# Q, K and V projections and the rounding of the feed-forward weights, woven into the attention loop

## The chip, the cores and the metric

One Trainium2 chip, 8 cores. Each core runs the same program on one batch element; nothing is exchanged. The metric is the device time of the slowest core in microseconds. In code and profile PE is TensorE (PEld its weight loads), DVE VectorE, ACT ScalarE, POOL GpSimd, SP SyncE; a trailing q marks an engine's DMA queue.

## The reference

Per batch element (2048 tokens, 1024 channels, 16 heads of 64, hidden size 4096):

```python
xn = _layernorm(x)
q, k, v = xn @ wq.T + bq, xn @ wk.T + bk, xn @ wv.T + bv
attn = softmax(where(key_mask, q k^T * Dh**-0.5, -inf))
a = (attn @ v) @ wo.T + bo
h = bit_linear(xn, w1)          # activations rounded to 8 bits, weights to -1, 0, 1
h = silu(depthwise_conv1d(h, conv_w, conv_b))
f = bit_linear(h, w2)
out = x + a + f
```

`weight_quant` divides each of w1 and w2 by its mean absolute value, rounds, and clips to -1..1.

## The kernel before

The program is written engine by engine, with semaphores placed by hand; every engine executes its instructions in the order written. Its stages follow each other:

1. Layernorm and transposes give `xnT` (bf16, for Q, K, V) and `xqT` (8 bit values, for the feed-forward part). ACT sums the absolute values of w1 and w2 meanwhile (64 chunks of 128x1024).
2. Q and K projection (`p2_tensor`, L473): 64 blocks of 8 matmuls of 512 columns, one PSUM bank each out of three; DVE adds the bias into `qT` and `kT` (L518). In the same stage the 64 weight chunks come in a second time: ACT multiplies and adds a large constant (L386), subtracts it again (L392), DVE clips to -1..1 (L507, `wclip`), and SP stores the chunk to HBM (L415). DVE's order is one evacuation of a Q or K block, then one `wclip`, so the two streams advance in step. ACT issues the load of a chunk (`qdma2`, L376) between its activations.
3. V projection (L489, bias matmul L494): 64 blocks of 8 matmuls of 256 columns and one of a single row; DVE copies to `v_sb` (L531).
4. Attention (`p3_tensor`): 8 head pairs x 4 query blocks = 32 tiles of 16 key blocks, 512 iterations j. An iteration computes the scores of two heads (L592, L595, on two halves of the array's rows), then the product with V of the iteration before (L562, L566, `emit_ctx(j - 1)`), and ACT computes exp of the scores (L617). The scores of j wait for exp of j-2 (two score buffers). At the end of a tile DVE copies the sums out of PSUM (L631, L633, L635), PE spreads the denominators over the partitions (L576, L578), and DVE inverts and multiplies (L638, L640). The scores of the next tile's first key block are issued ahead of this, those of the second after it.
5. The output projection (L672, L675), then the feed-forward part with the rounded weights.

`qT`, `kT` and `v_sb` lie in SBUF whole (all heads) through stages 2 to 4.

Of the kernel before, what the change touches and what calls it, by code (L numbers as in the profile page):

```python
# [9 lines left out]
F32 = mybir.dt.float32  # L10
# [23 lines left out]
def _build():  # L34
# [61 lines left out]
    g_bvb = nc.sbuf_tensor("bvb", [1, 1024], BF16); bvb = g_bvb.__enter__()  # L96

# [282 lines left out]
    def wq_scalar(s):  # L380
        s.wait_ge(sem("wmv"), WSC)
        qdma2(0, s); qdma2(1, s); qdma2(2, s); qdma2(3, s)
        for ch in range(NW):
            scl = sw1c if ch < W1CH else sw2c
            s.wait_ge(sem(f"ql{ch % 4}"), 16 * (ch // 4 + 1))
            s.activation(out=wf[:, (ch % 4) * 1024:(ch % 4 + 1) * 1024],  # L386
                         in_=wf[:, (ch % 4) * 1024:(ch % 4 + 1) * 1024],
                         func=AF.Identity,
                         bias=meff[:, 0:1], scale=scl[:, 0:1]).then_inc(sem("wqs"), 1)
            inc("wqs")  # L390
            s.wait_ge(sem("wqs"), val("wqs"))
            s.activation(out=wf[:, (ch % 4) * 1024:(ch % 4 + 1) * 1024],  # L392
                         in_=wf[:, (ch % 4) * 1024:(ch % 4 + 1) * 1024],
                         func=AF.Identity,
                         bias=meffneg[:, 0:1]).then_inc(sem("wqs"), 1)
            inc("wqs")
            if ch + 4 < NW:
                s.wait_ge(sem("wqv"), ch + 1)
                qdma2(ch + 4, s)
    on("scalar", wq_scalar)  # L400


# [32 lines left out]
    def p2_gload(g):
# [5 lines left out]
        for pi, wd in enumerate([wq_d, wk_d]):  # L441
            for m in range(8):
                r = pi * 8 + m
                b = r % 2
                if r >= 2:
                    g.wait_ge(sem("p2ev"), 4 * (r - 1))
                g.dma_start(out=wblk[:, b * 1024:(b + 1) * 1024],
                            in_=wcol_src(wd, m)).then_inc(sem(f"p2wl{b}"), 16)
                inc(f"p2wl{b}", 16)
        for quar in range(4):  # L450
            if quar >= 1:
                g.wait_ge(sem("p2vev"), 16 * quar)
            g.dma_start(out=wvq[:],
                        in_=wv_d[quar]).then_inc(sem("p2vl"), 16)
            inc("p2vl", 16)
    on("gpsimd", p2_gload)

    def p2_tensor(t):
        t.wait_ge(sem("p0v"), MEFF)
        t.wait_ge(sem("p1ev"), P1EV)  # L460
        for pi in range(2):
            for m in range(8):
                r = pi * 8 + m
                b = r % 2
                t.wait_ge(sem(f"p2wl{b}"), 16 * (r // 2 + 1))
                for qb in range(4):
                    n = r * 4 + qb
                    slot = n % 3
                    ps = psA[:, slot * 512:(slot + 1) * 512]
                    if n >= 3:  # L470
                        t.wait_ge(sem("p2ev"), n - 2)
                    for cc in range(NCH):
                        mm = t.matmul(ps, wblk[:, b * 1024 + cc * 128:b * 1024 + (cc + 1) * 128],  # L473
                                      xnTv[:, cc, qb * 512:(qb + 1) * 512],
                                      start=(cc == 0), stop=(cc == NCH - 1))
                    mm.then_inc(sem("p2mm"), 1)
                    inc("p2mm")
        for quar in range(4):
            t.wait_ge(sem("p2vl"), 16 * (quar + 1))
            for ti in range(NT):  # L480
                r = quar * NT + ti
                slot = r % 3
                ps = psA[:, slot * 512:slot * 512 + 256]
                if r < 3:
                    t.wait_ge(sem("p2ev"), 64)
                else:
                    t.wait_ge(sem("p2vev"), r - 2)
# [6 lines left out]
                mm = t.matmul(ps, onesb[0:1, 0:128], bvb[0:1, quar * 256:(quar + 1) * 256],  # L494
                              start=False, stop=True)
                mm.then_inc(sem("p2vmm"), 1)
                inc("p2vmm")
    on("tensor", p2_tensor)

    def p2_vec(v):  # L500
        def wclip(ch):
            b4 = ch % 4
            b = ch % 2
            v.wait_ge(sem("wqs"), 2 * ch + 2)
            if ch >= 2:
                v.wait_ge(sem(f"wqst{ch % 2}"), 16 * (ch // 2))
            v.tensor_scalar(wqb[:, b * 1024:(b + 1) * 1024],  # L507
                            wf[:, b4 * 1024:(b4 + 1) * 1024],
                            -1.0, 1.0, OP.max, OP.min).then_inc(sem("wqv"), 1); inc("wqv")

        for pi, (dstv, bc) in enumerate([(qTv, bqc), (kTv, bkc)]):
            for m in range(8):
                r = pi * 8 + m
                for qb in range(4):
                    n = r * 4 + qb
                    slot = n % 3
                    v.wait_ge(sem("p2mm"), n + 1)
                    v.tensor_scalar(dstv[:, m, qb * 512:(qb + 1) * 512],  # L518
                                    psA[:, slot * 512:(slot + 1) * 512],
                                    bc[:, m:m + 1], None, OP.add).then_inc(sem("p2ev"), 1); inc("p2ev")  # L520
                    if n >= 2:
                        wclip(n - 2)
        wclip(NW - 2)
        wclip(NW - 1)
        v.memset(v_v[:, :, :, 64:65], 1.0).then_inc(sem("p2vo"), 1); inc("p2vo")
        for quar in range(4):
            for ti in range(NT):
                r = quar * NT + ti
                slot = r % 3
                v.wait_ge(sem("p2vmm"), r + 1)  # L530
                v.tensor_copy(v_v[:, ti, 4 * quar:4 * quar + 4, 0:64],  # L531
                              psA[:, slot * 512:slot * 512 + 256].rearrange(
                                  "p (h d) -> p h d", h=4)).then_inc(sem("p2vev"), 1); inc("p2vev")
    on("vector", p2_vec)
    P2EV = val("p2ev")
    P2VEV = val("p2vev")
    P2VO = val("p2vo")

    for _g in (g_wvq, g_wblk, g_wqb, g_wf, g_xnT):
        _g.__exit__(None, None, None)  # L540

    g_ctx = nc.sbuf_tensor("ctx", [128, NCH * 2048], BF16); ctx = g_ctx.__enter__()
    ctxv = ctx.ap().rearrange("p (c t) -> p c t", c=NCH)
    g_dr = nc.sbuf_tensor("denrow", [1, 1024], F32); denrow = g_dr.__enter__()
    g_rr = nc.sbuf_tensor("rtile", [128, 512], F32); rtile = g_rr.__enter__()
    g_probs = nc.sbuf_tensor("probs", [128, 3 * 1024], BF16, side="right"); probs = g_probs.__enter__()

    def p3_tensor(t):
        t.wait_ge(sem("p2vo"), P2VO)
        t.wait_ge(sem("p2ev"), P2EV)  # L550
        t.wait_ge(sem("p2vev"), P2VEV)
        t.wait_ge(sem("p1bias"), P1BIAS)
# [31 lines left out]
        for j in range(NJ3):  # L584
# [15 lines left out]
            if j >= 1:  # L600
                emit_ctx(j - 1)
# [584 lines left out]
```

## Time and profile before

| | us |
|---|---|
| median of 3 runs | 2351.17 (2347.39 to 2354.25) |
| the profiled execution's own time | 2353.45 |
| its span (slowest core, 3) | 2351.9 |
| spans of the 8 cores | 2336.7 to 2351.9 |
| busy in the span: PE, DVE, ACT | 1497.3, 970.3, 1140.2 |
| mean granted TensorE clock of the cores | 0.877 to 0.883 |

Times in rows are microseconds from the span's start, unless marked ns. A span of a matmul includes the tail of its pipeline, so spans of neighbouring matmuls overlap. The stages stand one behind the other, so what counts is which engine or which wait ends last in each stage. The clock is given as a share of full speed: 1.00 is 2.4 GHz and 0.50 is 1.2 GHz.

### The profile page before, as it was taken

Reading aid. Unit: us, or ns where it says so; the run is one execution under the profiler, and the core shown is the slowest. Engines: PE = TensorE matmul, PEld = TensorE weight load, DVE = VectorE, ACT = ScalarE, POOL = GpSimd, SP = SyncE. Lnnn points to the kernel's source line nnn. Section 1 sums busy time; section 2 is a strip of 40 time slices with the busy share of each in tenths; the row PEclk is TensorE's granted clock in tenths of the full one; section 3 lists DMA queues with packets and bytes.
Section 4 is the critical chain, followed back from the end, with each engine's and each line's share of the span. In section 5 each row is a group of like instructions: output and inputs, shape, how many; then the busy total and the mean of one; then the engine's idle time right before and its main releaser. Section 6 shows DMA issues by size and latency. Waiting matters only on the chain.

```text
span 2351.9 us, 24087 instructions; the slowest of 8 cores (2336.7 to 2351.9 us)
## 1 busy us (share of the span) xinstructions
PE 1497.3 (64%) x6986; PEld 550.0 (23%) x6986; DVE 970.3 (41%) x1391; ACT 1140.2 (48%) x1332; POOL 101.3 (4%) x193
## 2 busy tenths in 40 slices
PE   0111655567777777777777769765676666765766
PEld 0111211134211111111111123332222322332322
DVE  5776333322232323232222312577842783278033
ACT  3443556520667676767677610334630661075034
POOL 0000000000000000000000000111100110011000
PEclk9999888878989898989988879987888788887978
DMA  5664898721000000000000020122235224322534
GB/s 173 200 212 141 209 212 219 223 83 19 1 1 1 0 1 1 0 1 1 0 1 1 1 45 1 59 74 75 68 88 141 64 67 136 102 77 74 146 112 144
DMA packets 117954, 186.32 MB, mean 79 GB/s; under 512 B 44482, under 2 KB 77379, under 8 KB 117828
## 3 DMA queue, kind: packets, MB, share of 16 engines
q10 hardware_dynamic: 36864, 83.90, 12.2%
q0 software_dynamic: 16864, 50.35, 8.4%
q1 hardware_dynamic: 64100, 50.52, 7.2%
q8 instruction: 63, 1.03, 0.2%
q14 instruction: 63, 0.52, 0.1%
HBM read 167.95 MB, written 25.17 MB: 82 GB/s over the span
## 4 chain that ended last, share of the span: by engine, by line
PE 37%; ACT 20%; DVE 18%; DMA 13%; issue 10%; ACTq 1%; DVEq 1%; SPq 0%; POOL 0%; POOLq 0%
ACT probs L617 11%; PE psA L814 6%; PE psC L562 5%; PE psC L861 5%; PE psA L592 4%; DVE amax L986 4%; DMA wf<-w_t 4%; PE psC L566 3%; DMA w2q_sb<-w2q_stage 3%; PE psA L489 3%; PE psA L672 3%; ACT wf L386 3%; ACT wf L392 2%; DMA w1q_stage<-wqb 2%; PE psC L576 2%
## 5 line engine op out<-in xcount | busy, mean ns | idle before, releaser
L617 ACT ACTIVATE probs<-psA,bias_exp 128x1024 bf16<-128x1024 f32 x512 | 550.4, 1112 | 214.2 <-PE psA L595 211.6
L814 PE MATMUL psA<-xqT,w1q_sb 128*128 128x512 bf16 x1024 | 293.3, 437 | 156.0 <-DVE u_sb L1010 95.4
L562 PE MATMUL psC<-probs,v_sb 128*65 128x512 bf16 x512 | 212.5, 415 | 113.9 <-ACT probs L617 96.4
L631 DVE CAST ctx<-psC 64x512 bf16<-64x512 f32 x32 | 21.9, 683 | 498.1 <-PE psC L566 498.1
L592 PE MATMUL psA<-qT,kT 64*128 64x512 bf16 x512 | 214.8, 420 | 0.8 <-DVE v_sb L531 0.8
L724 ACT ACTIVATE u_sb<-psA,cws 128x512 f32<-128x512 f32 x128 | 87.1, 681 | 264.4 <-PE psA L819 264.2
L595 PE MATMUL psA<-qT,kT 64*128 64x512 bf16 x512 | 215.0, 420 | 0.0
L861 PE MATMUL psC<-w2q_sb,hq 128*128 128x512 bf16 x576 | 165.8, 399 | 72.2 <-DMA w2q_sb<-w2q_stage 42.3
L566 PE MATMUL psC<-probs,v_sb 128*65 128x512 bf16 x512 | 210.5, 411 | 0.0
L473 PE MATMUL psA<-xnT,wblk 128*128 128x512 bf16 x512 | 142.1, 429 | 99.8 <-DVE kT L518 50.7
L746 ACT ACTIVATE qscr<-qscr,meff 128x512 f32<-128x512 f32 x128 | 91.5, 715 | 225.7 <-DVE qscr L1021 213.2
L814 PEld LDWEIGHTS psA<-xqT,w1q_sb 128*128 128x128 bf16 x1024 | 101.1, 107 | 286.0 <-issue 217.7
L1005 DVE SCALAR_TENSOR_TENSOR u_sb<-psA,cws,u_sb 128x512 f32<-128x512 f32 x128 | 95.8, 748 | 89.4 <-ACT u_sb L724 89.4
L638 DVE RECIPROCAL rtile<-psC 128x512 f32<-128x512 f32 x32 | 107.4, 3357 | 60.1 <-PE psC L578 60.1
L181 PE MATMUL psB<-identb_s,xqb_t 128*128 128x128 bf16 x128 | 16.2, 306 | 161.4 <-DVE xnT L243 161.4
L562 PEld LDWEIGHTS psC<-probs,v_sb 128*65 128x65 bf16 x512 | 57.0, 111 | 264.1 <-issue 264.1
L955 DVE TENSOR_TENSOR out_t<-xr_t,y_attn 128x512 f32<-128x512 f32 x32 | 22.0, 688 | 223.2 <-PE psD L861 196.2
L507 DVE TENSOR_SCALAR wqb<-wf 128x1024 bf16<-128x1024 f32 x64 | 44.4, 694 | 163.1 <-ACT wf L392 138.4
L592 PEld LDWEIGHTS psA<-qT,kT 64*128 64x128 bf16 x512 | 47.9, 94 | 262.8 <-issue 262.8
L576 PE MATMUL psC<-denrow,onesr_s 1*64 1x512 f32 x64 | 47.5, 832 | 96.1 <-DVE denrow L635 96.1
L202 ACT ACTIVATE wf<-wf 128x1024 f32<-128x1024 f32 x64 | 67.5, 1054 | 82.2 <-DMA wf<-w_t 78.8
L986 DVE TENSOR_REDUCE amax<-h_act 128x512 f32<-128x2048 f32 x28 | 103.0, 3677 | 5.7 <-ACT h_act L735 5.7
(134 smaller groups left out, 1999.0 us busy)
## 6 DMA issues: line engine op xcount, KB each, us to landing
wf<-w_t ACTq DMA_DIRECT2D x128, 512.0 KB, 5.2
w1q_sb<-w1q_stage POOLq DMA_DIRECT2D x128, 256.0 KB, 2.9
w2q_sb<-w2q_stage SPq DMA_DIRECT2D x128, 128.0 KB, 2.2
w2q_sb<-w2q_stage ACTq DMA_DIRECT2D x128, 128.0 KB, 2.2
x_t<-x SPq DMA_DIRECT2D x16, 512.0 KB, 6.5
w1q_stage<-wqb SPq DMA_DIRECT2D x32, 256.0 KB, 6.3
w2q_stage<-wqb SPq DMA_DIRECT2D x32, 256.0 KB, 3.6
xr_t<-x POOLq DMA_DIRECT2D x32, 256.0 KB, 4.0
```

The lines of the kernel that those rows point to most:

```text
L473: mm = t.matmul(ps, wblk[:, b * 1024 + cc * 128:b * 1024 + (cc + 1) * 128], xnTv[:, cc, qb * 512:(qb + 1) * 512], start=(cc == 0), stop=(c ...
L562: t.matmul(psC[0:65, 0:512], v_sb[:, kcj * 1040 + hAj * 65:kcj * 1040 + hAj * 65 + 65], probs[:, pslot * 1024:pslot * 1024 + 512], start=( ...
L566: mm = t.matmul(psC[0:65, 512:1024], v_sb[:, kcj * 1040 + hBj * 65:kcj * 1040 + hBj * 65 + 65], probs[:, pslot * 1024 + 512:pslot * 1024 + ...
L576: t.matmul(psC[0:64, 1024:1536], onesr[0:1, 0:64], denrow[0:1, 0:512], start=True, stop=True)
L592: t.matmul(sA, kTv[0:64, hp, kc * 128:(kc + 1) * 128], qTv[0:64, hp, qb * 512:(qb + 1) * 512], start=True, stop=True, tile_position=(0, 0))
L595: mm = t.matmul(sB, kTv[64:128, hp, kc * 128:(kc + 1) * 128], qTv[64:128, hp, qb * 512:(qb + 1) * 512], start=True, stop=True, tile_positi ...
L617: s.activation(out=probs[:, pslot * 1024:(pslot + 1) * 1024], in_=psA[:, pp * 1024:(pp + 1) * 1024], func=AF.Exp, scale=0.125, bias=bias_e ...
L638: v.reciprocal(rtile[:], psC[:, 1024:1536]).then_inc(sem("p3nv"), 1); inc("p3nv")
L814: t.matmul(ps[:, 0:512], w1q_sb[:, b * 1024 + cc * 128:b * 1024 + (cc + 1) * 128], xqTv[:, cc, tb * 512:tb * 512 + 512], start=(cc == 0), ...
L861: mm = t.matmul(psm2, hq_v[:, jc, tt * 128:(tt + 1) * 128], w2q_sb[:, b2 * 512:(b2 + 1) * 512], start=(jc == 0), stop=(jc == NJC - 1))
L986: v.reduce_max(amax2[:], hT[:, :, 4 * k:4 * k + 4], axis=AX, apply_absolute_value=True).then_inc(sem("p4fo"), 1)
L1005: v.scalar_tensor_tensor(u_sb[:, ub * 512:(ub + 1) * 512], ps[:, 1:513], cws[:, jc * 3 + 1:jc * 3 + 2], u_sb[:, ub * 512:(ub + 1) * 512], ...
```

## The change

Stages 2, 3 and 4 become one. Ahead of the attention loop only what the first head pair needs is computed: 4 Q blocks, 4 K blocks, 16 V blocks (`PROLOG`, 24 blocks). All others are spread over the loop by a table (`seg_sched`): in head pairs 0 to 5 one block at every fourth iteration (8 Q and K blocks of the next pair in the first two tiles, 8 V blocks in the last two), in pair 6 one Q or K block at every eighth, in pair 7 none. A block stands behind `emit_ctx(j - 1)`. All blocks share one PSUM bank, `psD`, so each waits until DVE has emptied it for the one before (`pde`). `qT` and `kT` shrink to 2 head pairs, `v_sb` to 2 groups of 4 heads, all used in turn, and `wvq` doubles. The weight chunks move too: load, two activations and clip of one chunk to every 8 iterations. Each `emit_ctx` has one more wait, for the V block that it reads.

```diff
-    on("tensor", p2_tensor)
...
+        def prod_block(item):
+            kind, a, b = item
+            i = pidx[item]
+            if i >= 1:
+                t.wait_ge(sem("pde"), i)
+            if kind in ("q", "k"):
+                t.wait_ge(sem("lq" if kind == "q" else "lk"), 16 * (a + 1))
+                off = 0 if kind == "q" else 1024
                 for cc in range(NCH):
...
+                    mm = t.matmul(psD[:, 0:512],
+                                  wblk[:, off + cc * 128:off + (cc + 1) * 128],
+                                  xnTv[:, cc, b * 512:(b + 1) * 512],
+                                  start=(cc == 0), stop=(cc == NCH - 1))
...
             if kcj == 0:
                 t.wait_ge(sem("p3ev2"), 3 * itj)
             t.wait_ge(sem("p3exp"), jj + 1)
+            t.wait_ge(sem("pde"), pidx[("v", qvj, kcj)] + 1)
...
+        for item in prods[:PROLOG]:
+            prod_block(item)
         NJ3 = NHP * NQB * NT
         for j in range(NJ3):
...
             if j >= 1:
                 emit_ctx(j - 1)
+            for item in seg_sched[hp].get(jl, []):
+                prod_block(item)
...
+    def p23_scalar(s):
+        s.wait_ge(sem("wmv"), WSC)
+        s.wait_ge(sem("p1bias"), P1BIAS)
+        for ch in range(4):
+            qdma2(ch, s)
+        NJ3 = NHP * NQB * NT
+        for j in range(NJ3):
+            if j % 8 == 0:
+                chl = j // 8 + 3
+                if 4 <= chl < NW:
+                    s.wait_ge(sem("wqv"), chl - 3)
+                    qdma2(chl, s)
...
+            s.activation(out=probs[:, pslot * 1024:(pslot + 1) * 1024],
+                         in_=psA[:, pp * 1024:(pp + 1) * 1024],
+                         func=AF.Exp, scale=0.125,
+                         bias=bias_exp[:, kcn:kcn + 1]).then_inc(sem("p3exp"), 1)
+            inc("p3exp")
+            if j % 8 == 2 and j // 8 < NW:
+                wq_acts(s, j // 8)
...
+        for item in prods[:PROLOG]:
+            evac_prod(item)
+        NJ3 = NHP * NQB * NT
+        for j in range(NJ3):
...
+            for item in seg_sched[hp].get(jl, []):
+                evac_prod(item)
+            if j % 8 == 6 and j // 8 < NW:
+                wclip(j // 8)
+            if kc == NT - 1:
                 v.wait_ge(sem("p3pf"), (it + 1) * NT)
...
     def p35_gload(g):
         g.wait_ge(sem("p3pf"), P3PF)
+        g.wait_ge(sem("wqv"), NW)
+        g.wait_ge(sem("wqst0"), WQST0)
+        g.wait_ge(sem("wqst1"), WQST1)
```

`jl` is the iteration's number within its head pair. `wq_acts` holds the two activations of L386 and L392 unchanged, `evac_prod` the DVE instructions of L518 and L531, and POOL loads the projection weights one head pair ahead (`p23_gload`).

## Rows read from the trace of the kernel before

**Rows 1.** Windows by stage: length, busy (count) of PE, PEld, DVE, ACT, POOL; clock, DMA, GB/s.

```profile
235.70:490.00 254.30, 146.64 (x535) 52.52 (x536) 86.22 (x127) 152.81 (x129) 7.91 (x15) 0.87 0.81 213
490.00:598.20 108.20, 85.40 (x556) 52.97 (x553) 28.01 (x66) 0.95 (x1) 1.58 (x3) 0.83 0.11 22
598.20:1366.00 767.80, 560.01 (x2172) 133.52 (x2172) 206.28 (x156) 551.69 (x513) 0.14 (x1) 0.89 0.00 1
```

**Rows 2.** Timeline of two iterations within a tile: start, duration, what [idle before].

```profile
703.00 2.14 ACT L617 ACTIVATE probs<-psA,bias_exp 128x1024 bf16<-128x1024 f32 x2 [0.19 <-PE psA L595]
...
704.26 0.38 PE L562 MATMUL psC<-probs,v_sb 128*65 128x512 bf16 x1 [0.39 <-ACT probs L617]
704.79 0.39 PE L592 MATMUL psA<-qT,kT 64*128 64x512 bf16 x1
705.33 1.11 ACT L617 ACTIVATE probs<-psA,bias_exp 128x1024 bf16<-128x1024 f32 x1 [0.19 <-PE psA L595]
```

**Rows 3.** Timeline of the end of a tile and the start of the next.

```profile
719.51 1.08 PE L576 MATMUL psC<-denrow,onesr_s 1*64 1x512 f32 x1 [3.01 <-DVE denrow L635]
...
721.41 0.60 PE L592 MATMUL psA<-qT,kT 64*128 64x512 bf16 x1
...
721.58 3.36 DVE L638 RECIPROCAL rtile<-psC 128x512 f32<-128x512 f32 x1 [2.33 <-PE psC L578]
...
722.17 1.11 ACT L617 ACTIVATE probs<-psA,bias_exp 128x1024 bf16<-128x1024 f32 x1 [5.38 <-PE psA L595]
...
722.95 0.61 PE L592 MATMUL psA<-qT,kT 64*128 64x512 bf16 x1
```

**Rows 4.** Windows around two such tile ends, columns as in rows 1.

```profile
721.20:724.60 3.40, 3.40 (x12) 0.69 (x10) 3.02 (x1) 2.00 (x2) 0.00 (x0) 0.50 0.00 0
724.60:739.80 15.20, 12.09 (x54) 3.07 (x52) 1.03 (x2) 13.66 (x14) 0.00 (x0) 1.00 0.00 1
...
697.10:700.70 3.60, 3.60 (x12) 0.82 (x12) 3.36 (x2) 2.26 (x3) 0.00 (x0) 0.54 0.00 0
```

**Rows 5.** Timeline of the end of the first tile of all.

```profile
623.25 1.08 PE L576 MATMUL psC<-denrow,onesr_s 1*64 1x512 f32 x1 [2.90 <-DVE denrow L635]
```

**Rows 6.** Timeline of the start of the Q and K stage.

```profile
235.75 16.36 PE L473 MATMUL psA<-xnT,wblk 128*128 128x512 bf16 x64 [2.33 <-DMA wblk<-wq_t]
239.43 0.75 DVE L518 TENSOR_SCALAR qT<-psA,bqc 128x512 bf16<-128x512 f32 x1 [4.97 <-PE psA L473]
...
246.13 1.24 ACT L386 ACTIVATE wf<-wf,meff,sw1c 128x1024 f32<-128x1024 f32 x1 [1.37 <-DVE wqb L507]
...
247.47 1.15 ACT L392 ACTIVATE wf<-wf,meffneg 128x1024 f32<-128x1024 f32 x1
```

**Rows 7.** The chain that ended last, output projection: start, us, what.

```profile
1382.40 3.57 PE psA L672 x8
...
1398.13 1.83 PE psA L672 x8
```

**Rows 8.** Timelines of the V stage: a block at full clock, then at half clock.

```profile
500.83 1.05 PE L489 MATMUL psA<-wvq,xnT 128*128 128x256 bf16 x8
...
502.02 1.05 PE L489 MATMUL psA<-wvq,xnT 128*128 128x256 bf16 x8
502.20 0.43 DVE L531 CAST v_sb<-psA 128x256 bf16<-128x256 f32 x1 [0.76 <-PE psA L494]
...
551.82 1.89 PE L489 MATMUL psA<-wvq,xnT 128*128 128x256 bf16 x8
...
553.96 1.05 PE L489 MATMUL psA<-wvq,xnT 128*128 128x256 bf16 x8
```

**Rows 9.** Groups of ACT by line and form; columns as in part 5 of the page.

```profile
L735 ACT ACTIVATE h_act<-u_sb,cbc 128x512 f32<-128x512 f32 x128 | 90.5, 710 | 2.7 <-DVE u_sb L1010 2.7
...
L617 ACT ACT_TABLE_LOAD x1 | 1.3, 1283 | 107.8 <-PE psA L595 107.8
L724 ACT ACT_TABLE_LOAD x1 | 1.3, 1283 | 120.4 <-PE psA L819 120.4
```

More of the change, by code:

```diff
@@ L378, in qdma2, with wq_acts @@
         inc(f"ql{ch % 4}", 16)
[L380 to L400, printed above, removed]
+    def wq_acts(s, ch):
+        scl = sw1c if ch < W1CH else sw2c
+        s.wait_ge(sem(f"ql{ch % 4}"), 16 * (ch // 4 + 1))
+        s.activation(out=wf[:, (ch % 4) * 1024:(ch % 4 + 1) * 1024],
+                     in_=wf[:, (ch % 4) * 1024:(ch % 4 + 1) * 1024],
+                     func=AF.Identity,
+                     bias=meff[:, 0:1], scale=scl[:, 0:1]).then_inc(sem("wqs"), 1)
+        inc("wqs")
+        s.wait_ge(sem("wqs"), val("wqs"))
+        s.activation(out=wf[:, (ch % 4) * 1024:(ch % 4 + 1) * 1024],
+                     in_=wf[:, (ch % 4) * 1024:(ch % 4 + 1) * 1024],
+                     func=AF.Identity,
+                     bias=meffneg[:, 0:1]).then_inc(sem("wqs"), 1)
+        inc("wqs")
     def wq_store(q):
@@ new lines, in _build @@
+    g_v_sb = nc.sbuf_tensor("vroll", [128, 2 * NT * 260], BF16, side="right"); v_sb = g_v_sb.__enter__()
+    v_v = v_sb.ap().rearrange("p (s t h d) -> p s t h d", s=2, t=NT, h=4)
+    g_probs = nc.sbuf_tensor("probs", [128, 3 * 1024], BF16, side="right"); probs = g_probs.__enter__()
+    g_wblk = nc.sbuf_tensor("wblk", [128, 2 * 1024], BF16); wblk = g_wblk.__enter__()
+    g_wvq = nc.sbuf_tensor("wvq", [128, 2 * 2048], BF16); wvq = g_wvq.__enter__()
+    prods = ([("q", 0, qb) for qb in range(4)] + [("k", 0, qb) for qb in range(4)]
+             + [("v", 0, ti) for ti in range(NT)])
@@ new lines, in _build @@
+    PROLOG = len(prods)
+    seg_prod = {}
+    for hp in range(NHP):
+        lst = []
+        if hp < NHP - 1:
+            lst += [("q", hp + 1, qb) for qb in range(4)]
+            lst += [("k", hp + 1, qb) for qb in range(4)]
+        if hp < 6:
+            lst += [("v", hp // 2 + 1, (hp % 2) * 8 + m) for m in range(8)]
+        seg_prod[hp] = lst
+        prods = prods + lst
+    pidx = {item: i for i, item in enumerate(prods)}
+    seg_sched = {}
+    for hp in range(NHP):
+        lst = seg_prod[hp]
+        mp = {}
+        for m, item in enumerate(lst):
+            mp.setdefault(m * 64 // max(len(lst), 1), []).append(item)
+        seg_sched[hp] = mp
@@ L436, in p2_gload, with p23_gload @@
+    NQK, NV = {}, {}
+    _nq = _nv = 0
+    for i, item in enumerate(prods):
+        if item[0] == "v":
+            _nv += 1
+        else:
+            _nq += 1
+        NQK[i], NV[i] = _nq, _nv
+    last_k = {hp: pidx[("k", hp, 3)] for hp in range(NHP)}
+    def p23_gload(g):
         g.dma_start(out=bvb[:], in_=bv_d[:]).then_inc(sem("p2bv"), 16)
@@ L440, in p2_gload @@
         g.wait_ge(sem("p1sq"), NT)
[L441 to L455, printed above, removed]
@@ L456, in _build @@
-    on("gpsimd", p2_gload)
-    def p2_tensor(t):
+        g.dma_start(out=wblk[:, 0:1024], in_=wq_d[0]).then_inc(sem("lq"), 16); inc("lq", 16)
+        g.dma_start(out=wblk[:, 1024:2048], in_=wk_d[0]).then_inc(sem("lk"), 16); inc("lk", 16)
+        g.dma_start(out=wvq[:, 0:2048], in_=wv_d[0]).then_inc(sem("lv0"), 16); inc("lv0", 16)
+        g.dma_start(out=wvq[:, 2048:4096], in_=wv_d[1]).then_inc(sem("lv1"), 16); inc("lv1", 16)
+        for hp in range(1, NHP):
+            g.wait_ge(sem("qkp"), 8 * (hp - 1) + 4)
+            g.dma_start(out=wblk[:, 0:1024], in_=wq_d[hp]).then_inc(sem("lq"), 16); inc("lq", 16)
+            g.wait_ge(sem("qkp"), 8 * hp)
+            g.dma_start(out=wblk[:, 1024:2048], in_=wk_d[hp]).then_inc(sem("lk"), 16); inc("lk", 16)
+            if hp == 2:
+                g.wait_ge(sem("vmm"), 16)
+                g.dma_start(out=wvq[:, 0:2048], in_=wv_d[2]).then_inc(sem("lv0"), 16); inc("lv0", 16)
+            if hp == 4:
+                g.wait_ge(sem("vmm"), 32)
+                g.dma_start(out=wvq[:, 2048:4096], in_=wv_d[3]).then_inc(sem("lv1"), 16); inc("lv1", 16)
@@ L459, in p2_tensor, with p23_tensor @@
+    on("gpsimd", p23_gload)
+    def p23_tensor(t):
         t.wait_ge(sem("p0v"), MEFF)
         t.wait_ge(sem("p1ev"), P1EV)
[L461 to L487, printed above, removed]
-                for cc in range(NCH):
-                    t.matmul(ps, xnTv[:, cc, ti * 128:(ti + 1) * 128],
-                             wvq[:, cc * 256:(cc + 1) * 256],
+        t.wait_ge(sem("p1bias"), P1BIAS)
@@ new lines, in prod_block @@
+        def prod_block(item):
[6 more added lines that the diff above has]
+                off = 0 if kind == "q" else 1024
+                for cc in range(NCH):
+                    mm = t.matmul(psD[:, 0:512],
+                                  wblk[:, off + cc * 128:off + (cc + 1) * 128],
+                                  xnTv[:, cc, b * 512:(b + 1) * 512],
+                                  start=(cc == 0), stop=(cc == NCH - 1))
+                mm.then_inc(sem("qkp"), 1)
+                inc("qkp")
+            else:
+                qv, ti = a, b
+                t.wait_ge(sem(f"lv{qv % 2}"), 16 * (qv // 2 + 1))
+                for cc in range(NCH):
+                    t.matmul(psD[:, 0:256],
+                             xnTv[:, cc, ti * 128:(ti + 1) * 128],
+                             wvq[:, (qv % 2) * 2048 + cc * 256:(qv % 2) * 2048 + (cc + 1) * 256],
@@ L491, in p2_tensor @@
                              start=(cc == 0), stop=False)
-                if quar == 0 and ti == 0:
+                if qv == 0 and ti == 0:
                     t.wait_ge(sem("p2bv"), 16)
[L494 to L497, printed above, removed]
-    on("tensor", p2_tensor)
[L500 to L533, printed above, removed]
@@ L548, in p3_tensor @@
[L548 to L552, printed above, removed]
+                mm = t.matmul(psD[:, 0:256], onesb[0:1, 0:128],
+                              bvb[0:1, qv * 256:(qv + 1) * 256], start=False, stop=True)
+                mm.then_inc(sem("vmm"), 1)
+                inc("vmm")
         def emit_ctx(jj):
```

115 lines of the change are left out of this document (62 added, 53 removed).

## The prediction, made before the changed kernel ran

> **What bounds the kernel now.** I read the windows by stage first, since the stages stand one behind the other [rows 1]. Q and K with the weight chunks take 254 us, V 108 us, attention 768 us. The first two run from 235.7 to 598.2 us: 362.5 us in which PE is busy 232 us by its spans and ACT 154 us. In attention ACT is busy 552 of 768 us, which looks like room for the 154 us, and PE 560 us, which looks like room too. Whether it is room is decided by what ends last in an iteration, so I read the timeline next.
>
> Within a tile [rows 2] the engines wait for each other in a ring. An exp starts at 703.00 and takes 1.11 us; the product with V that needs it starts 0.15 us after its end, at 704.26; the scores behind it in PE's order start 0.53 us later, and the exp on these scores 0.54 us after that, at 705.33. So two iterations take 1.11 + 0.15 + 0.53 + 0.54 = 2.33 us, 1.165 us each, in which ACT idles 0.19 us per two. Neither engine is full, yet what is put into the ring lengthens it: in 2.33 us ACT has only 0.19 us to give and PE the 0.39 us that it waits for ACT.
>
> The rest of a tile is its end [rows 3]: PE sits 3.01 us until DVE has copied, spreads the denominators for 1.9 us, then issues the scores of the second key block; ACT idles 5.38 us. 32 tiles of 16 x 1.165 + 5.4 = 24.0 us make the 768 us. The clock belongs to it: the first iterations after this idle time run at 1.2 GHz, for 3.4 to 3.6 us [rows 4], and take 722.95 - 721.41 = 1.54 us instead of 1.165.
>
> **The change, step by step**, against the profiled execution's own 2353.45 us (2.3 us above the median of the runs, no matter here).
>
> *Removed*: 235.7 to 598.2 us, 362.5 us [rows 1].
>
> *Added ahead of the loop*: 24 blocks in one PSUM bank, so block and evacuation no longer overlap. A Q block at half clock takes 239.43 - 235.75 = 3.68 us until DVE starts, and 0.75 us of DVE [rows 6]; 8 matmuls take 3.57 us at half and 1.83 us at full clock [rows 7], so at full clock 1.94 + 0.75 us. PE starts again 0.25 us later (two waits, priced below): 2.9 us. A V block: 502.20 - 500.83 + 0.43 + 0.25 = 2.05 us at full clock [rows 8]. 8 x 2.9 + 16 x 2.05 = 56 us, and the first blocks start at half clock as now; with two to four of them so I take 63 us. Bounds: 56, and 85 if all stay at half clock (8 x 4.7 + 16 x 3.0).
>
> *Added to ACT*: 64 pairs of activations, each 247.47 + 1.15 - 246.13 = 2.49 us [rows 6]. A pair stands behind exp j and holds up exp j+1. PE's queue has at that moment nothing but what waits for this exp: the scores one ahead are done, the block of j+2 stands behind it. So the pair is fully on the path, less the 0.14 us stall it swallows: 64 x 2.35 = 150 us. The issues of loads stand at j % 8 = 0 under a block or a tile's end, hidden but for the last pair of heads: 2 us.
>
> *Added to PE*: 56 Q and K and 48 V blocks, behind the product of j-1 and ahead of the scores of j+1, hence within the ring. At such a place exp j runs 1.11 us, but the next scores come a block later. One Q or K block adds 1.83 us less the 0.14 us stall that follows no more, 1.7 us; a V block 502.02 - 500.83 = 1.19, less 0.14, 1.05 us [rows 8]. Away from tile ends there are 40 and 36 of them: 68 + 38 = 106 us. At tile ends, 16 and 12, the block comes just behind the denominators where the clock is at half: 3.57 us, but then fewer plain iterations are left for the slow stretch, which before lost some 0.8 us there; I take 2.7 us for Q or K. The V block is 553.96 - 551.82 = 2.14 us at half clock, net 1.65 us [rows 8]. 43 + 20 = 63 us. (Full clock there would be 1.8 and 1.2 us: 19 us less.)
>
> *DVE*: evacuations and clips hide, if a tile's end doesn't make them late. The reciprocal of 3.36 us [rows 3] and 0.7 us of product stand ahead of the evacuation of the block at a tile's start; PE's next block comes after that block itself and four iterations (at least 1.8 + 4.7 us), so it finds the bank empty. If it were late, each of 28 tile ends would pay about 1 us.
>
> *One wait more in each `emit_ctx`*, behind the one that comes late. The trace prices it: the denominator matmuls wait for DVE alone in the first tile, idle 2.90 us [rows 5], and for a second, long satisfied semaphore in every later one, 3.01 us [rows 3]. 0.107 us per two iterations of the ring, in the share at full clock: 256 x 0.107 x 0.89 = 24 us. Bounds 0 and 27.
>
> *Clock*. Each pair leaves PE idle: after exp j ends it has a product and scores left, until 0.15 + 0.53 + 0.2 = 0.9 us, and then waits for exp j+1 until 2.49 + 1.11 + 0.25 = 3.85 us, so 2.9 us, near to the 3.01 us at a tile's end behind which the clock was 0.50 for 3.4 us [rows 3, 4]. (In the Q and K stage, with idle times of about 2 us, it was 0.87 on the mean [rows 1].) Behind the pair stands a product and, two iterations on, a block, with PE the last to end: 3.4 to 3.6 us at half clock, with one block in it, lose half of their length plus what is still left of the block, about 2.1 us with a Q or K block, 1.7 us with a V block, 1.0 us in the pairs of heads 6 and 7. All 64 times: 24 x 2.1 + 24 x 1.7 + 16 x 1.0 = 107 us. Not every gap need tip it: 75 us. Bounds 0 and 107.
>
> *Unchanged*: output projection and feed-forward. The last clip stands at j = 510, its store lands while the tile ends.
>
> Sum: 63 + 150 + 2 + 106 + 63 + 24 + 75 = 483 us against 362.5: +120.5 us, 2353.45 + 120.5 = **2474 us**.
>
> **Table loads.** Exp and Identity now alternate 64 times. The trace has one load ahead of the first exp (1283 ns), and one ahead of L724, whose Identity then alternates 128 times with the Silu of L735 without another [rows 9]; I take it that exp's table holds Identity too, and one load.
> The Trainium skill, "ScalarE: Activation LUTs", section "Table sets: the hidden batching unit", says that cheap functions such as identity are in every set; by that nothing is added. Its section "What ACT_TABLE_LOAD costs" puts a switch at 2.66 us with the drain, so that 128 switches would be an estimated 340 us.
>
> **Rivals.**
>
> *A, the clock doesn't fall behind the pairs*: everything else as above, 2399 us. For it: the blocks are dense work close behind the gap. Against it: a tile's end.
>
> *B, reloads*: 128 x 1.283 = 164 us more, 2638 us, if exp's table lacks Identity. For it: a load stands ahead of exp though Identity had just run [rows 9]. Against it: so it does ahead of L724, where both functions then shared.
>
> *C, it is faster*: the dense blocks keep PE at full clock even through the tile ends. Then the 75 us, the 19 us at tile ends with a block, and what slow iterations cost now (32 x 0.8 = 26 us) fall away, and without the price of the wait (24 us), 2474 - 144 = 2330 us. It decides only if nearly all of this comes together: 120 us must be saved, and the tile's idle time, which now drops the clock, stays. So it needs the clock to behave otherwise than in rows 3 and 4.
>
> *D, ring slack*: pairs and blocks overlap better than I see, for instance the pair's 2.49 us hide the block two iterations on (1.7 us of 48). That takes 48 x 1.4 = 67 us off: 2407 us. PE's order speaks against it.
>
> *E, prologue and loop at half clock more than thought*: +22 and +32 us, 2528 us.
>
> **How the numbers follow.** Forecast with part or all of the clock term 0.60; A 0.13, D 0.07, E 0.08, B 0.05, C 0.05, a mixture that ends within 0.3% of now 0.02. The range takes A, D and most of E in: 2395 to 2520 us, leaving out B, C and the end of E. Faster by over 0.3% (about what a measurement of this kernel tells from no change) 0.05, within 0.3% 0.02, slower 0.93.
>
> **What would show it.** Stage 2 and 3 gone, first scores near 299 us. The loop some 1188 us long instead of 766. ACT's exps still 1.11 us; idle before them that ends with PE's scores, about 1.7 us after each block. PE idle near 2.9 us behind each pair, the clock 0.50 in the stretch behind it, the loop's mean clock below 0.89. Two iterations in plain stretches 2.44 us instead of 2.33. One table load in the loop. The forecast is wrong if the clock stays at 1.00 behind the pairs, if blocks appear while ACT is busy with a pair, or if reloads are seen.

## The result and the profile after

The changed kernel is slower: 2465.75 us (median of 10 runs, 2454.73 to 2478.16) against 2352.44 us (10 runs). The ratio is 1.0484, 95% interval 1.0457 to 1.051, so 113 us more. The forecast was 2474 us, range 2395 to 2520. The profiled execution took 2474.83 us of its own, 121 us more than the profiled one of before; the forecast sum was 120.5 us against that one. Medians are over all executions of a kernel; ratios leave out the few in which the cores of one die ran longer at a lower clock.

Windows by stage of the changed kernel, core 7 (slowest, 2473.2 us), columns as in [rows 1]: what is left ahead of the loop, the loop, everything behind it.

```profile
core 7: us, PE busy (x) PEld busy (x) DVE busy (x) ACT busy (x) POOL busy (x), PEclk, DMA share, GB/s
239.40:309.70 70.30, 49.04 (x210) 23.26 (x210) 12.41 (x23) 0.00 (x0) 1.06 (x2) 0.71 0.25 54
309.70:1483.00 1173.30, 827.58 (x3053) 239.53 (x3052) 307.87 (x326) 691.29 (x641) 9.33 (x15) 0.80 0.17 45
1483.00:2473.20 990.20, 681.84 (x3460) 288.40 (x3460) 496.98 (x656) 339.60 (x513) 89.68 (x168) 0.82 0.30 87
```

Against [rows 1] 362.5 us of projection stages became 70.3 us, and 768 us of attention 1173 us. ACT does 691 us of work in the loop where it did 552, at a lower share of the time (59% instead of 72%), and the clock fell from 0.89 to 0.80. On core 3, the slowest before, the two stretches are 74.4 and 1169 us; over the 8 cores the first is 68.9 to 74.4 us. One thing sets core 7 apart: in this execution cores 4 to 7 have stretches at a granted clock of 0.81, between the two levels, 243 to 331 us in each core, on core 7 from 635 to 794 us among others. Cores 0 to 3 have none. Their loop runs at 0.82 to 0.84 and takes 1154 to 1166 us from the first exp to the end of the last, that of cores 4 to 7 1161 to 1171 us. So the loop's clock is compared on cores 0 to 3 below.

Two blocks ahead of the loop, on one PSUM bank, from the timeline of core 7 (start, duration, what, idle before):

```profile
246.70 1.89 PE L497 MATMUL psD<-xnT,wblk 128*128 128x512 bf16 x8 [1.11 <-DVE qroll L633]
...
249.70 1.89 PE L497 MATMUL psD<-xnT,wblk 128*128 128x512 bf16 x8 [1.11 <-DVE qroll L633]
```

```profile
304.49 1.87 PE L507 MATMUL psD<-wvq,xnT 128*128 128x256 bf16 x8 [0.79 <-DVE vroll L627]
...
307.55 1.87 PE L507 MATMUL psD<-wvq,xnT 128*128 128x256 bf16 x8 [0.87 <-DVE vroll L627]
```

The Q block takes 3.0 us (forecast 2.9). The V blocks take 3.0 us because they are still at half clock here (1.87 us of matmuls, as in [rows 8] at half clock): the clock was 1.00 through the Q and K blocks, fell at 269 us, in the V blocks, and stayed low to the loop. That is where 69 to 74 us instead of 63 come from.

A pair of activations within the loop, the V block behind it, and the stretch after it:

```profile
561.33 1.24 ACT L387 ACTIVATE wf<-wf,meff,sw1c 128x1024 f32<-128x1024 f32 x1
...
564.00 2.10 ACT L599 ACTIVATE probs<-psA,bias_exp 128x1024 bf16<-128x1024 f32 x2
565.34 0.38 PE L530 MATMUL psC<-probs,vroll 128*65 128x512 bf16 x1 [2.64 <-ACT probs L599]
565.77 1.34 PE L507 MATMUL psD<-wvq,xnT 128*128 128x256 bf16 x8
...
567.37 0.60 PE L565 MATMUL psA<-qroll,kroll 64*128 64x512 bf16 x1
...
568.13 1.11 ACT L599 ACTIVATE probs<-psA,bias_exp 128x1024 bf16<-128x1024 f32 x1 [2.03 <-PE psA L568]
```

PE sits 2.64 us until the exp that the pair held up (forecast 2.9 us), then runs product, block and scores in a row, and ACT sits 2.03 us until these scores. Neither covers the other. The windows of this stretch show the clock: 1.00 while PE idles, half speed from 1.1 us after it starts again.

```profile
562.90:565.30 2.40, 0.00 (x0) 0.00 (x0) 0.00 (x0) 2.36 (x3) 0.00 (x0) 1.00 0.01 3
566.40:569.80 3.40, 3.40 (x12) 0.85 (x11) 1.02 (x2) 1.25 (x2) 0.00 (x0) 0.51 0.06 15
```

A tile's start, with a V block between denominators and scores:

```profile
576.75 1.89 PE L507 MATMUL psD<-wvq,xnT 128*128 128x256 bf16 x8
...
578.89 0.60 PE L565 MATMUL psA<-qroll,kroll 64*128 64x512 bf16 x1
```

```profile
579.65 2.26 ACT L599 ACTIVATE probs<-psA,bias_exp 128x1024 bf16<-128x1024 f32 x2 [6.44 <-PE psA L568]
```

The block runs at half clock, 2.14 us from its start to the scores, exactly the price of [rows 8]. Groups of ACT by line and form, to be held against [rows 9]:

```profile
L599 ACT ACTIVATE probs<-psA,bias_exp 128x1024 bf16<-128x1024 f32 x512 | 550.4, 1109 | 472.9 <-PE psA L568 471.0 <-issue 0.5
...
L599 ACT ACT_TABLE_LOAD x1 | 1.3, 1283 | 88.2 <-PE psA L568 88.2
```

One table load in the loop, exps as long as before (1109 ns), and 471 us of ACT's time in waiting for scores, 212 us before.

### The profile page after: what moved, and what is told of

Same layout as the page of the kernel before. It is cut to its first block, busy times and chain, and to the rows that moved or that the text cites. A ratio compares the mean times of both kernels' runs of the same rounds, so it can differ in the third digit from the quotient of the medians.

```text
span 2473.2 us, 24716 instructions; the slowest of 8 cores (2438.0 to 2473.2 us)
## 1 busy us (share of the span) xinstructions
PE 1592.5 (64%) x6986; PEld 577.5 (23%) x6986; DVE 970.5 (39%) x1392; ACT 1126.4 (46%) x1331; POOL 103.0 (4%) x193
## 4 chain that ended last, share of the span: by engine, by line
PE 44%; ACT 16%; DVE 16%; issue 12%; DMA 10%; ACTq 1%; DVEq 0%; SPq 0%; POOL 0%; POOLq 0%
ACT probs L599 11%; PE psD L497 7%; PE psA L839 5%; PE psC L530 5%; PE psC L886 5%; PE psA L565 5%; DVE amax L1011 4%; DMA wf<-w_t 4%; PE psD L507 4%; PE psC L534 3%; DMA w2q_sb<-w2q_stage 3%; PE psA L697 3%; PE psC L544 2%; ACT wf L387 2%; DVE u_sb L1030 2%
## 5 line engine op out<-in xcount | busy, mean ns | idle before, releaser
L599 ACT ACTIVATE probs<-psA,bias_exp 128x1024 bf16<-128x1024 f32 x512 | 550.4, 1109 | 472.9 <-PE psA L568 471.0
L530 PE MATMUL psC<-probs,vroll 128*65 128x512 bf16 x512 | 225.8, 441 | 251.1 <-ACT probs L599 242.2
L568 PE MATMUL psA<-qroll,kroll 64*128 64x512 bf16 x512 | 227.1, 444 | 0.0
L565 PE MATMUL psA<-qroll,kroll 64*128 64x512 bf16 x512 | 227.0, 443 | 0.0
L534 PE MATMUL psC<-probs,vroll 128*65 128x512 bf16 x512 | 222.8, 435 | 0.0
L886 PE MATMUL psC<-w2q_sb,hq 128*128 128x512 bf16 x576 | 171.5, 410 | 69.6 <-DMA w2q_sb<-w2q_stage 39.8
L497 PE MATMUL psD<-xnT,wblk 128*128 128x512 bf16 x512 | 175.3, 505 | 10.5 <-DVE qroll L633 4.5
L530 PEld LDWEIGHTS psC<-probs,vroll 128*65 128x65 bf16 x512 | 58.1, 113 | 410.0 <-issue 410.0
L627 DVE CAST vroll<-psD 128x256 bf16<-128x256 f32 x64 | 27.2, 426 | 279.0 <-PE psD L513 279.0
L544 PE MATMUL psC<-denrow,onesr_s 1*64 1x512 f32 x64 | 57.6, 997 | 96.4 <-DVE denrow L655 96.4
L565 PEld LDWEIGHTS psA<-qroll,kroll 64*128 64x128 bf16 x512 | 48.2, 94 | 258.8 <-issue 256.3
L507 PE MATMUL psD<-wvq,xnT 128*128 128x256 bf16 x512 | 96.7, 353 | 13.3 <-DVE vroll L627 12.2
```

The source lines that it names most:

```text
L497: mm = t.matmul(psD[:, 0:512], wblk[:, off + cc * 128:off + (cc + 1) * 128], xnTv[:, cc, b * 512:(b + 1) * 512], start=(cc == 0), stop=(cc ...
L507: t.matmul(psD[:, 0:256], xnTv[:, cc, ti * 128:(ti + 1) * 128], wvq[:, (qv % 2) * 2048 + cc * 256:(qv % 2) * 2048 + (cc + 1) * 256], start ...
L530: t.matmul(psC[0:65, 0:512], v_v[:, qvj % 2, kcj, laj, 0:65], probs[:, pslot * 1024:pslot * 1024 + 512], start=(kcj == 0), stop=(kcj == NT ...
L534: mm = t.matmul(psC[0:65, 512:1024], v_v[:, qvj % 2, kcj, laj + 1, 0:65], probs[:, pslot * 1024 + 512:pslot * 1024 + 1024], start=(kcj == ...
L565: t.matmul(sA, kTv[0:64, hp % 2, kc * 128:(kc + 1) * 128], qTv[0:64, hp % 2, qb * 512:(qb + 1) * 512], start=True, stop=True, tile_positio ...
L568: mm = t.matmul(sB, kTv[64:128, hp % 2, kc * 128:(kc + 1) * 128], qTv[64:128, hp % 2, qb * 512:(qb + 1) * 512], start=True, stop=True, til ...
```

## The experiments

All ratios are against the kernel before, run on the same chip; the changed kernel stands at 1.0484 in this measure. What part of a gain comes at full clock and what part is the clock's is read from a table in the next section.

**One wait in `emit_ctx`.**

```diff
-            t.wait_ge(sem("pde"), pidx[("v", qvj, kcj)] + 1)
+            if itj % 8 == 0:
+                t.wait_ge(sem("pde"), pidx[("v", qvj, kcj)] + 1)
```

> Changed kernel, but the extra wait in emit_ctx stands only in the first tile that reads a V group (tiles 0, 8, 16, 24), 28 of 32 tiles have the one wait of the kernel before. Theory ring: two plain iterations fall from 2.44 to 2.33 us; 448 x 0.053 x 0.85 = 20 us less than the changed kernel's 2466, so 2446 us (1.040 of before). Rival (the wait is taken while PE streams): no change, 2466 (1.048).

2434.52 us, 1.0338 (1.0305 to 1.0372). 0.0146 x 2352 = 34 us less, not 20. The wait is on the path. The expectation had counted its price at full clock alone; by the table some 18 of the 34 us are the clock's, which in this kernel stays up more often without the wait.

**The same wait added to the kernel before.**

```diff
             t.wait_ge(sem("p3exp"), jj + 1)
+            t.wait_ge(sem("p2vev"), P2VEV)
```

> Kernel before with one more wait in emit_ctx, behind the wait for exp, on a semaphore that has had its value since the V stage. Theory ring: 24 us by the forecast, up to 32 us by what its removal gave in e1_onewait: 2376 to 2384 us (1.010 to 1.014). Rival (it is taken for nothing, and e1_onewait gained by something else): 2352 (1.000).

2392.86 us, 1.0148 (1.0129 to 1.0168): 35 us. Both directions agree. Two rows of its timeline show the ring: two iterations take 2.44 us where they took 2.33 us in [rows 2], and ACT's idle time is 0.32 us instead of 0.19.

```profile
906.02 2.12 ACT L618 ACTIVATE probs<-psA,bias_exp 128x1024 bf16<-128x1024 f32 x2 [0.45 <-PE psA L596]
...
908.46 1.11 ACT L618 ACTIVATE probs<-psA,bias_exp 128x1024 bf16<-128x1024 f32 x1 [0.32 <-PE psA L596]
```

That is the forecast's 0.107 us per two iterations. Over all 8 cores the iterations behind the first of each tile take some 27 us more in the whole loop, and the stretch from a tile's first exp to its second, the end of the tile before, takes 6.11 us instead of 5.91, 6 us more in 31 of them.

**The two activations apart.**

```diff
-            if j % 8 == 2 and j // 8 < NW:
-                wq_acts(s, j // 8)
+            if j % 8 == 2 and j // 8 < NW:
+                wq_act1(s, j // 8)
+            if j % 8 == 5 and j // 8 < NW:
+                wq_act2(s, j // 8)
```

> Changed kernel, but the two activations of a weight chunk stand apart: the first at j % 8 = 2, the second at j % 8 = 5. Same work on every engine. Theory clock: PE's idle time of 2.6 to 2.9 us behind a pair becomes two of some 1.7 us (1.24 + 1.11 + 0.25 - 0.9), the clock no longer falls behind them, 75 us and 64 x 0.14 = 9 us come back: 2382 us (1.013). Rival (the pairs don't set the clock): only the 9 us, 2457 us (1.044).

2389.66 us, 1.0153 (1.0125 to 1.0181): 78 us less with the same work on every engine. About half of it is the clock's, which confirms the term but not its size: on cores 0 to 3 the loop's clock is 0.86 to 0.88 where it was 0.82 to 0.84, and by the table the slow iterations give back some 43 us. The other 35 us come at full clock, where the expectation had 9: an activation that stands alone swallows more of ACT's idle time than the 0.14 us it was given. Eight iterations with their chunk and two V blocks take 13.3 us instead of 14.0. The loop of its core 7:

```profile
309.70:1399.00 1089.30, 769.00 (x3045) 230.79 (x3043) 310.24 (x323) 676.54 (x640) 7.39 (x14) 0.85 0.19 49
```

**The block into the pair's gap.**

```diff
+            pos = m * 64 // max(len(lst), 1)
+            if pos % 8 == 4:
+                pos -= 1
+            mp.setdefault(pos, []).append(item)
-            mp.setdefault(m * 64 // max(len(lst), 1), []).append(item)
```

> Changed kernel, but the blocks at j % 8 = 4 stand one iteration earlier, at j % 8 = 3, that is behind the last product that does not wait for the exp held up by the pair. Theory ring: 48 blocks run while ACT does its pair, 24 x 1.7 + 24 x 1.05 = 66 us less, and PE's idle time there shrinks to 1.1 us (Q, K) or 1.7 us (V), which gives back up to 60 us of clock: 2340 us (0.995; 1.021 if the clock gives nothing). Rival (a block adds its time wherever it stands): 2466 (1.048).

2361.01 us, 1.0024 (1.0004 to 1.0045): 108 us less from moving 48 blocks by one iteration. That is more than the 66 us of the blocks alone, and 18 us short of all that was expected with the clock; by the table some 44 us of it are the clock's, of 60 hoped for. The place decides, not the work.

**The block into the wait for DVE at a tile's end.** `prod_block` of the next tile's first block is called in `emit_ctx` ahead of the wait for the copies:

```diff
             if kcj == NT - 1:
+                if jj + 1 < NJ3:
+                    for item in seg_sched[(jj + 1) // 64].get((jj + 1) % 64, []):
+                        prod_block(item)
                 t.wait_ge(sem("p3ev2"), 3 * itj + 3)
```

> Changed kernel, but the 27 blocks at a tile's start are issued ahead of the denominator matmuls, in the 3.0 us in which PE waits for DVE's copies. Theory ring: 15 x 2.7 + 12 x 1.65 = 60 us less, and since PE idles only 1.2 us (Q, K) or 1.8 us (V) ahead of the denominators the clock falls less there: up to 23 us more. 2385 to 2406 us (1.014 to 1.023). Rival (the Q and K blocks run at half clock there, 3.57 us, and delay the denominators): 10 us worse than that.

2378.39 us, 1.0097 (1.007 to 1.0123): 91 us less, above what was expected (60 to 83 us). Timeline of such a tile end:

```profile
556.19 1.03 PE L507 MATMUL psD<-wvq,xnT 128*128 128x256 bf16 x8
...
559.36 0.61 PE L547 MATMUL psC<-denrow,onesr_s 1*64 1x512 f32 x1 [1.93 <-DVE denrow L659]
...
560.37 0.39 PE L568 MATMUL psA<-qroll,kroll 64*128 64x512 bf16 x1
...
560.91 2.12 ACT L603 ACTIVATE probs<-psA,bias_exp 128x1024 bf16<-128x1024 f32 x2 [4.40 <-PE psA L571]
```

With the block in it PE's wait is 1.93 us instead of 3.01, and the clock is still full at the denominators: 559.36 to 560.37 us, 1.0 us, where [rows 3] have 1.9 us. The forecast had taken these 1.9 us as fixed. They are not: over all 8 cores the denominators take less than 1.2 us at 50% of the tile ends of the kernel before, at 20% in the changed kernel (cores 0 to 3) and at 78% here, and 1.82, 2.08 and 1.51 us on the mean. ACT's idle time is 4.40 us, less than the 5.38 us of before. The clock now falls later, behind the tile's first pair: the slow iterations within the tiles cost 83 us instead of 67, and take back a part of the gain.

**The pairs left out.**

```diff
-                wq_acts(s, j // 8)
+                ch = j // 8
...
+                s.activation(out=wf[:, (ch % 4) * 1024:(ch % 4) * 1024 + 8],
+                             in_=wf[:, (ch % 4) * 1024:(ch % 4) * 1024 + 8],
+                             func=AF.Identity,
+                             bias=meff[:, 0:1], scale=scl[:, 0:1]).then_inc(sem("wqs"), 2)
```

> Changed kernel with the two 1024-column activations of each weight chunk cut to one of 8 columns (the rounding of the feed-forward weights is left out, everything else stays). Theory: the 64 pairs on the path (150 us less 64 x 0.25 for the small ones) and the clock behind them (75 us) go: 2466 - 134 - 75 = 2257 us (0.958). Rival (the clock is not due to the pairs): 2332 us (0.990).

2282.03 us, 0.9668 (0.9648 to 0.9688): 192 us less, nearer to 209 than to 134. This kernel leaves the rounding of the weights out. By the table some 55 us of the 192 are the clock's. Loop of its slowest core: clock 0.89, as before the change.

```profile
309.00:1283.00 974.00, 732.88 (x3038) 224.96 (x3038) 306.71 (x325) 558.81 (x569) 7.56 (x14) 0.89 0.20 54
```

**The blocks cut to one matmul.**

```diff
-                for cc in range(NCH):
+                ncc = NCH if i < PROLOG else 1
+                for cc in range(ncc):
```

> Changed kernel in which each block of the loop does one matmul of its eight (seven eighths of the projection work of head pairs 1 to 7 is left out; waits, evacuations and order stay). Theory ring: 40 x 1.6 + 36 x 0.75 = 91 us within tiles and 16 x 2.3 + 12 x 1.1 = 50 us at tile starts go, and behind a pair the slow stretch has no dense block in it, up to 40 us more: 2285 to 2325 us (0.971 to 0.988). Rival (PE has room in the loop, the blocks cost little and the time is in the pairs and waits): 2420 us or more.

2333.02 us, 0.9898 (0.9867 to 0.9928): 138 us less, near the 141 us of the blocks in the ring. This kernel leaves seven eighths of the projection work of head pairs 1 to 7 out. The part about the clock was wrong. Its loop runs at the lowest clock of all kernels here, presumably since the thinned blocks leave PE idle still more:

```profile
309.00:1340.00 1031.00, 729.10 (x2303) 160.66 (x2302) 306.45 (x323) 691.95 (x634) 8.49 (x14) 0.74 0.20 51
```

**Activations and blocks in step.** One wait in `emit_ctx`; activations at j % 8 = 2 and 6, a block behind each at 3 and 7, the clip at 7:

```diff
-            mp.setdefault(m * 64 // max(len(lst), 1), []).append(item)
+            pos = m * 64 // max(len(lst), 1) + 3
+            mp.setdefault(pos, []).append(item)
...
-            if j % 8 == 6 and j // 8 < NW:
+            if j % 8 == 7 and j // 8 < NW:
                 wclip(j // 8)
```

> Changed kernel with one wait in emit_ctx, the activations of a chunk at j % 8 = 2 and 6, and every block one iteration behind an activation (j % 8 = 3 and 7; none at a tile's start any more). Theory ring: an activation and a block together cost what the later of them needs, 1.9 us with a Q or K block and 1.3 us with a V block, instead of both: 24 x 3.8 + 24 x 2.6 + 8 x 3.1 + 8 x 2.35 = 197 us in place of 394, the wait's 32 us less: 2240 us (0.952). Rival (costs add wherever they stand): 2390 us as e2_split.

2319.13 us, 0.9834 (0.9817 to 0.985), faster than the kernel before but 79 us above the expectation. Its waits from 310 to 1320 us (engine and line, released by, us in total, times, longest):

```profile
ACT probs L603 <- PE psA L572: 238.0, 225, 5.4
...
ACT probs L603 <- DVE wqb L624: 81.7, 37, 2.9
```

The later activation had pushed the clip up to ACT's wait for it, which stands ahead of the next load at j % 8 = 0. That was tried next, with SP issuing the loads behind its stores.

```diff
             inc(f"wqst{b}", 16)
+            if ch + 4 < NW:
+                qdma2(ch + 4, q)
```

> e7_both with SP issuing the loads of the weight chunks behind its stores, so that ACT no longer waits for the clip at j % 8 = 0. Theory: e7_both came out 79 us above its expectation, and its trace has ACT idle 81.7 us until a clip of DVE; this goes: 2319 - 80 = 2239 us (0.951). Rival (the stall only moves to the scores behind): 2300 us or more.

2241.95 us, 0.9509 (0.9482 to 0.9536), 3 us from the expectation.

**Everything at the tile's end.** Block ahead of the denominators, one wait, and both pairs of a tile where ACT idles; loads by SP:

```diff
-            if j % 8 == 2 and j // 8 < NW:
-                wq_acts(s, j // 8)
+            if j % NT == 0:
+                wq_acts(s, 2 * (j // NT))
+                wq_acts(s, 2 * (j // NT) + 1)
...
-            if j % 8 == 6 and j // 8 < NW:
-                wclip(j // 8)
+            if j % NT == 2:
+                wclip(2 * (j // NT))
+                wclip(2 * (j // NT) + 1)
```

> Changed kernel with one wait in emit_ctx, the blocks of a tile's start ahead of the denominators as in e4_tileend, and both pairs of a tile behind the exp of its first key block, where ACT idles some 5.4 us; SP issues the loads of the weight chunks. Theory ring: 4 x 1.24 us of activations fit into that idle time, so pairs (150), their clock (75), tile-start blocks (88) and wait (32) go, and the 106 us of blocks within a tile stay: 2121 us from the changed kernel, 2145 us from the kernel before (362.5 less, prologue 72, blocks 106, clock at tile ends -23). 2145 us (0.912). Rival (the pairs overrun the idle time and delay the exp of the second key block by 1 us or more per tile): 2180 us.

2193.45 us, 0.9307 (0.9283 to 0.9331), 48 us above the expectation and 13 us above the rival. Part of the reason is visible in the next kernel, whose loop is the same.

**And three PSUM banks ahead of the loop.**

```diff
+            if i < PROLOG:
+                ps = psA[:, (i % 3) * 512:(i % 3 + 1) * 512]
+                if i >= 3:
+                    t.wait_ge(sem("pde"), i - 2)
+            else:
+                ps = psD[:, 0:512]
+                t.wait_ge(sem("pde"), i)
```

> e8_tileend_all with the 24 blocks ahead of the loop in three PSUM banks in turn, as in the kernel before, instead of one. Theory: block and evacuation overlap again, 8 x 1.1 + 16 x 0.86 = 22 us less at full clock, up to 30 us if more of them now run at full clock: 2193 - 26 = 2167 us (0.920). Rival (the blocks are bound by something else, or the clock is no better): 2185 us or more.

2157.41 us, 0.9149 (0.9127 to 0.9172), the best kernel of the study, 8.5% faster than the one before the change. It gave 36 us (0.0158 x 2356 = 37 by the ratios), more than 26. The first window starts ahead of the first Q block, which comes at 236.6 us: from there to the first scores it is 35.7 us, 34.9 to 36.5 over the cores, at full clock, instead of 70.9 to 74.1 us in the kernel before this one.

```profile
231.50:272.00 40.50, 37.34 (x225) 21.38 (x222) 14.90 (x37) 0.00 (x0) 3.20 (x6) 1.00 0.51 105
272.00:1160.00 888.00, 705.91 (x3044) 220.59 (x3044) 304.59 (x324) 689.63 (x639) 7.39 (x14) 0.91 0.22 60
```

A tile end in it:

```profile
563.17 1.23 ACT L387 ACTIVATE wf<-wf,meff,sw1c 128x1024 f32<-128x1024 f32 x1
...
566.87 1.15 ACT L393 ACTIVATE wf<-wf,meffneg 128x1024 f32<-128x1024 f32 x1
567.03 0.39 PE L576 MATMUL psA<-qroll,kroll 64*128 64x512 bf16 x1
...
567.92 2.10 ACT L606 ACTIVATE probs<-psA,bias_exp 128x1024 bf16<-128x1024 f32 x2
```

The four activations run from 563.17 to 568.0 us. The scores of the second key block come at 567.03 and could release their exp 0.54 us later [rows 2], at 567.57: it starts at 567.92, 0.35 us late, since the block has also shortened the tile end that the pairs were to fit into. 32 x 0.35 = 11 us of the miss. Most of the other 37 us is the clock: the expectation had tile ends give 23 us of it back, but the slow iterations behind them cost 36 us (table) where they cost 25 us before the change.

## Why the prediction was right, step by step

The traces let the clock's part be told from the rest. Columns 1 and 2 are the sums of the mean times, from exp to exp, of iterations 8 to 15 of a tile, over those that lie wholly at clock 1.00. Column 3 is what iterations 1 to 15 of all tiles took beyond such iterations at the same place of a tile (where there was none, the place eight iterations away), an estimate. All 8 cores; column 3 leaves out the cores whose profile has stretches at 0.81 (4 to 7 of the changed kernel, 0 to 3 of the one with the blocks in the gap).

| kernel | eight iterations, Q and K blocks, us | the same, V blocks | slow iterations, us in the loop |
|---|---|---|---|
| before | 9.32 | 9.32 | 25 |
| before, with the wait | 9.77 | 9.76 | 26 |
| changed | 15.10 | 13.97 | 67 |
| one wait | 14.84 | 13.53 | 49 |
| activations apart | 14.56 | 13.26 | 24 |
| blocks in the gap | 13.44 | 12.73 | 23 |
| blocks at the tile's end | 15.17 | 13.77 | 83 |
| pairs left out | 13.24 | 11.94 | 12 |
| everything at the tile's end | 12.87 | 11.45 | 36 |

- **The ring** (what is put between an exp and the scores two on is on the path, though both engines have idle time): right. Moving 48 blocks by one iteration gave 108 us, moving 27 others 91 us, with no work taken away.
- **Ahead of the loop**, 63 us: 68.9 to 74.4 us over the cores. The Q block's 2.9 us was right (3.0). Mis-sized was the clock: the forecast had the first "two to four" blocks at half clock, where the Q and K blocks ran at 1.00 and the last V blocks, 13 on core 7, at half. With three banks the same blocks take 35 to 37 us at a clock of 1.00.
- **Pairs**, 150 us, **and clock**, 75 us: leaving the pairs out gave 192 us, where both terms together say 225. The small activation that stayed costs nothing that shows: its two iterations take 2.46 us, as do two without it. Of the 192 us some 55 are the clock's (67 to 12 in the table) and the rest, about 2.1 us for each pair, is the pair's own time, forecast as 2.35. The step that was too dear is the stall that a pair swallows: 0.14 us in the forecast, some 0.4 us by this. Taking the pair apart gave 43 us of clock, so the term is real and some 20 us too large, and rival A, by which it would be 0, is out.
- **Blocks**, 106 + 63 us: one matmul instead of eight gave 138 us where 141 us of ring were expected. Within tiles the price was right: without the pairs, two Q or K blocks add 13.24 - 9.77 = 3.5 us to eight iterations and two V blocks 2.2 us, 1.7 and 1.1 us each. At tile starts it was too low. A tile's first two iterations take 3.4 us more than before with a Q or K block and 2.2 us more with a V block, less some 0.2 us for the wait, where the forecast had 2.7 and 1.65: about 10 us in all. The V block itself takes 2.14 us as priced; a part of what was left out is the clock at the denominators.
- **One wait more**, 24 us, bounds 0 and 27: 34 us taken away, 35 us added. The price of 0.107 us per two iterations was right: 9.77 - 9.32 us is 0.45 us in eight. Wrong was the upper bound. The wait also lengthens the tile's end, by 6 us in all, and in the changed kernel it has the clock down more often, 18 us; the forecast had put both at nothing.
- **Table loads**: one, as taken; rival B is out. The Trainium skill, "ScalarE: Activation LUTs", "Table sets: the hidden batching unit", has identity in every set, and this trace agrees for exp: 128 Identity activations among 512 exps, one load of 1283 ns.
- **Evacuations** hidden: in the whole trace PE waits for DVE ahead of V blocks for 12.2 us, and that is 15 waits of 0.8 us ahead of the loop. **Output projection and feed-forward** unchanged: on core 3 it is 987 us from the last exp to the end before, 985 us after.
- **Sum**: the loop took 402 us more on core 7 and 395 us on cores 0 to 3, where 420 were forecast, the blocks ahead of it 6 to 11 more than forecast. Pairs and clock were some 20 us too dear each; the wait, the tile starts and the blocks ahead of the loop some 10 us too cheap each. The terms cancelled in part, so that 2474 came nearer to 2466 than each of them deserves. That the profiled execution hit the sum within 1 us is luck: it is 9 us above the median, and its slowest core has the stretches at 0.81.
- **Rival C** (faster, by blocks that keep the clock up) was out: the loop's clock fell from 0.89 to 0.82 to 0.84 on cores 0 to 3. But its mechanism is real where the block stands inside the idle time: with the blocks at the tile's end the clock stayed full at the denominators of 78% of the tile ends. **Rival D** fell with the in-order queue: blocks hide under a pair only if placed in its gap. The slack that does exist, some 0.3 us more per pair than forecast, is a third of what it asked for. **Rival E** held by a third to a half ahead of the loop, 6 to 11 of its 22 us, and not in the loop.

## What to carry to other kernels

Idle shares of two engines that wait for each other in a ring are no room: work put between them lengthens the ring by nearly its full time, whatever the busy shares say. To hide work, find for each engine the stretch in which it waits longest and put that engine's own extra instruction at that point of its queue; here the same work was 4.8% slower when spread evenly and 8.5% faster with the pairs and a quarter of the blocks in the two stretches at the end of a tile, the second wait gone and three banks ahead of the loop; the other 76 blocks still stood in the ring. And in a ring count every wait: a semaphore satisfied long ago cost 35 us in 512 iterations.

## What the runs showed of the hardware that was not expected

- A second, satisfied wait behind a late one costs PE the 0.11 us between [rows 5] and [rows 3] each time that the ring waits there: 35 us over 512 iterations of the kernel before.
- The granted clock is a poor measure of time by itself. The kernel with one matmul to a block ran its loop at 0.74, the lowest here, and was 138 us faster than the changed one, though it also had less work. On core 7 of the changed kernel the clock was 0.72 from 640 to 790 us, and the two head pairs there took 154 and 151 us; on core 0, at 0.81 to 0.86 in the same stretch, they took 151 and 147 us. What a low clock costs depends on whether PE is the one that ends last at that moment.
- A third granted clock, 0.81, stands in the records of two kernels, on the four cores of one die each time: 243 to 331 us per core in the changed kernel, 98 to 128 us in the one with the blocks in the gap. No run here shows what brings it.
- The clock fell in V blocks on one PSUM bank, behind two of them with 1.2 us of work at full clock and 0.8 us of idle time each. With 2.2 us of work at half clock and 0.8 us of idle time it did not rise again until the loop; with three banks the same blocks ran at 1.00 throughout.
